# A graph layer with routed experts: index loads on two queues, step links made later, expert rows laid out by partition

**Trace summary.** The page is one execution under the profiler, slowest core; times in us unless marked ns, Lnnn a source line. Parts: engine busy times, 40 slices in busy tenths (PEclk is TensorE's granted clock), DMA queues, the critical chain, the costliest instruction groups (busy, mean ns, idle before and its releaser), DMA issues. The chain is left out here.

```text
span 1103.0 us, 14794 instructions
## 1 busy us (share of the span) xinstructions
PE 810.7 (74%) x3650; PEld 518.8 (47%) x3650; DVE 696.7 (63%) x1806; ACT 503.0 (46%) x1260; POOL 546.4 (50%) x580
## 2 busy tenths in 40 slices
PE   4599448777677787776877873889977349999940
PEld 2356234444444554444544441434445238888830
DVE  7666438878777888778787877952238552222226
ACT  0233566566565675666665730211126234444420
POOL 2011577777777777777777721300000026777620
PEclk9899658989988889899798988889988759999985
DMA  5011664444334344444443310072002112222248
GB/s 174 10 49 49 160 205 109 109 109 109 108 108 109 106 109 109 109 109 109 109 109 108 108 37 0 1 224 93 0 1 81 39 39 72 95 93 96 86 124 263
DMA packets 66296, 105.78 MB, mean 96 GB/s; under 512 B 16281, under 2 KB 49070, under 8 KB 66222
## 3 DMA queue, kind: packets, MB, share of 16 engines
q0 software_dynamic: 25152, 70.42, 22.9%
q1 hardware_dynamic: 41070, 34.50, 9.8%
HBM read 87.94 MB, written 16.93 MB: 95 GB/s over the span
## 5 line engine op out<-in xcount | busy, mean ns | idle before, releaser
L601 POOL DMA_INDIRECT steps_rows<-node_table,plan_step_srcI x416 | 397.1, 955 | 135.5 <-issue 124.6
L971 PE MATMUL steps_psHome<-steps_rows,steps_hotHome 128*128 128x272 f32 x832 | 310.8, 487 | 63.6 <-DVE edges_home L757 33.2
L757 DVE TENSOR_TENSOR edges_home<-edges_home,steps_psHome 128x272 f32 x416 | 179.8, 432 | 97.8 <-PE steps_psHome L971 70.8
L971 PEld LDWEIGHTS steps_psHome<-steps_rows,steps_hotHome 128*128 128x128 f32 x832 | 155.3, 220 | 149.6 <-DVE edges_home L757 82.7
L645 ACT ACTIVATE steps_away<-plan_iota,plan_negRel 128x128 bf16<-128x128 f32 x416 | 132.0, 389 | 0.0
L836 DVE TENSOR_TENSOR steps_rows<-steps_rows,steps_psExp 128x1024 f32<-128x1024 f32 x104 | 126.2, 1214 | 0.3 <-ACT steps_psExp L672 0.3
L1795 POOL DMA_INDIRECT experts_xg<-x_rows,dense_gatherI x54 | 61.2, 1133 | 93.9 <-POOLq L1980 77.8
L680 ACT CAST steps_hotHome<-steps_hot 128x512 f32<-128x512 bf16 x104 | 64.2, 617 | 68.7 <-PE steps_psHome L971 68.7
L1801 POOL DMA_INDIRECT expert_rows<-experts_zo,dense_scatterI x54 | 53.4, 989 | 36.8 <-DVE experts_zo L1860 29.5
L252 PE MATMUL project_psQKV<-nodes_wqkv,project_xnT_ring 128*128 128x512 f32 (+1 forms) x200 | 69.6, 492 | 0.0
L648 ACT ACTIVATE steps_hot<-steps_away 128x512 bf16<-128x512 bf16 x104 | 65.5, 630 | 3.3
(11 more groups left out here) (324 smaller groups left out, 1278.8 us busy)
## 6 DMA issues: line engine op xcount, KB each, us to landing
steps_rows<-node_table,plan_step_srcI POOLq DMA_INDIRECT x416, 2.8
experts_z<-expert_rows SPq DMA_DIRECT2D x12, 512.0 KB, 8.8
node_table<-project_qkv SPq DMA_DIRECT2D x25, 132.0 KB, 1.7
edges_x_rows<-node_table SPq DMA_DIRECT2D x1, 3200.0 KB
edges_x_rows<-in_x_dram SPq DMA_DIRECT2D x1, 3072.0 KB
dense_xN<-in_x_dram SPq DMA_DIRECT2D x1, 3072.0 KB
dense_ew<-in_L_ffn_expert_w_dram SPq DMA_DIRECT2D x4, 768.0 KB
x_rows<-route_x SPq DMA_DIRECT2D x6, 512.0 KB, 2.9
```

Of the source, the lines that this page charges most:

```text
L601: pool.indirect_dma_start(rows[b % RING][:, s, 0:ROW], None, io["table"], bass.IndirectOffsetOnAxis(plan["srcI"][:, b * SB + s:b * SB + s ...
L757: nc.vector.tensor_tensor(h, h, psHome[(k * SB + s) % BANKS][:, 0:HOME], ALU.add).then_inc(home_added, 1)
L971: nc.tensor.matmul(psHome[(k * SB + s) % BANKS][:, 0:HOME], hotHome[:, s // G % 2, s % G, :], rows[k][:, s, :], start=True, stop=True).the ...
```

**Old kernel.**

| what | value |
|---|---|
| time, median of 3 runs | 1104.4 us (1104.38 to 1105.3) |
| the profiled execution: its own time, its span | 1104.72 us, 1103.0 us |
| busy: TensorE, VectorE, ScalarE, GpSimd | 74%, 63%, 46%, 50% |
| granted TensorE clock, mean | 0.873 |
| gathers of the steps (L601, GpSimd) | 416, mean 955 ns, idle before them 124.6 us by their own issue, 11.0 us by TensorE |
| zeros into `home` (L363, GpSimd) | 2.17 to 8.15 us |
| first shift of VectorE beside it (L389) | 3.09 us, lasts 5.10 us |
| gathers, scatters of the experts (L1795, L1801, GpSimd) | 54 of 1133 ns, 54 of 989 ns, about 300 ns between two |
| one full expert tile on the chain of waits (TensorE) | 5.62 us |
| chain of waits at the end | scatter lands, `z` read 5.42 us, additions on VectorE, store |

**Task.**

```python
xn = _layernorm(x)
s = einsum('nhc,nhc->nh', Q(xn), K(xn)) / sqrt(32)
alpha = leaky_relu(s[src] + s[dst], 0.2)          # edges and self loops
a = exp(alpha - segment_max(alpha, dst)[dst]) / denom[dst]
attn = segment_sum(V(xn)[src] * a, dst)
h = batch_norm(xn + attn @ Wo + bo)
x = x + batch_norm(h + relu(h @ W1 + b1) @ W2 + b2)
f = _layernorm(x)
top_w, top_i = top_k(softmax(router(f)), 2)
out = x + sum_k(softmax(top_w)_k * expert[top_i_k](f))
```

**Change tried.** In `plan_steps` the eight loads of one element per edge tile go from SyncE's queue to ScalarE's; the odd 53 rows of x are loaded first, in two pieces of 48 and 5 rows, and the rest of x after them. `home` is zeroed by ScalarE (a copy of a zero) and not by GpSimd. ScalarE copies five of the six selected tables out of PSUM, the sources are selected second, and the arithmetic on the links of the steps stands in `run_steps`, on VectorE behind the edges' masks. The table `expert_rows` is laid out by partition: row p * 25 + j holds node j * 128 + p, so each partition reads four rows of a chunk in one run of 4 KB. `route_nodes` computes these rows. In `run_experts` the chunk of 53 rows is read, added and stored first, in pieces of 48 and 5 rows.

```diff
 # plan_steps, sync
-        (prevI and nextI: 2 x 4 loads of one element of each tile)
+        sp.wait_ge(x_pad, 1)
+        for lo, hi in ((0, NTAIL // 16 * 16), (NTAIL // 16 * 16, NTAIL)):
+            sp.dma_start(xN[lo:hi, NT - 1, :], io["x"][(NT - 1) * P + lo:(NT - 1) * P + hi, :]).then_inc(x_in, 16)
         sp.dma_start(xN[:, 0:NT - 1, :], io["x"][0:(NT - 1) * P, :].rearrange("(j p) d -> p j d", p=P)).then_inc(x_in, 16)
-        sp.wait_ge(x_pad, 1)
-        sp.dma_start(xN[0:NTAIL, NT - 1, :], io["x"][(NT - 1) * P:N, :]).then_inc(x_in, 16)
 # plan_steps, gpsimd
+        nc.gpsimd.memset(zero[:], 0.0).then_inc(zero_ready, 1)
-        nc.gpsimd.memset(home[:], 0.0)
 # plan_steps, scalar
+        act.wait_ge(pads, 4)
+        with nc.allow_non_contiguous_dma(reason="one element of each tile"):
+            for c in range(TCH):
+                lo, hi = max(1, c * TC), min(ET, (c + 1) * TC)
+                act.dma_start(prevI[lo - c * TC:hi - c * TC, c:c + 1], ends[lo - 1:hi - 1, :]).then_inc(idx_in, 16)
+            for c in range(TCH):
+                lo, hi = c * TC, min(ET - 1, (c + 1) * TC)
+                act.dma_start(nextI[0:hi - lo, c:c + 1], starts[lo:hi, :]).then_inc(idx_in, 16)
+        act.wait_ge(zero_ready, 1)
+        nc.scalar.copy(flat, bcast(zero[:, 0:1], [P, (NT + 1) * HOME]))
+        act.wait_ge(selected, 1)
+        nc.scalar.copy(dst[:], psSel[0][:, 0:STEPS]).then_inc(dst_kept, 1)
         act.wait_ge(var_ready, 1)
         nc.scalar.activation(xstd[:], xvar[:], ACT.Sqrt).then_inc(std_ready, 1)
+        act.wait_ge(selected, 3)
+        for n, name in enumerate(("prev", "first", "final")):
+            nc.scalar.copy(plan[name][:], psSel[2][n * 32:n * 32 + HEADS, 0:STEPS])
+        act.wait_ge(selected, 4)
+        nc.scalar.copy(plan["isLast"][:], psSel[3][:, 0:STEPS])
 # plan_steps, vector (behind the variance)
-        c.link(nc.vector.tensor_copy(dst[:], psSel[0][:, 0:STEPS]))
+        dve.wait_ge(selected, 2)
+        c.mark(nc.vector.tensor_copy(plan["srcI"][:], psSel[1][:, 0:STEPS]))
+        dve.wait_ge(dst_kept, 1)
         c.mark(nc.vector.tensor_tensor(plan["negRel"][:], wp128[:], dst[:], ALU.subtract))
-        (the copies of prev, first, final, the arithmetic on link, linked, through, throughBack, isLast, and srcI: 13 operations)
 # plan_steps, tensor
-        for n, (rows, width) in enumerate(((dstF[:, :, 0:P], P), (around[:], 96), (dstF[:, :, 1:P + 1], P), (srcF[:], P))):
+        for n, (rows, width) in enumerate(((dstF[:, :, 0:P], P), (srcF[:], P), (around[:], 96), (dstF[:, :, 1:P + 1], P))):
 # run_steps, vector, behind the loop over the edges' groups
+        c.mark(nc.vector.tensor_tensor(prev[:], first[:], prev[:], ALU.is_equal))
+        c.mark(nc.vector.tensor_tensor(final[:], first[:], final[:], ALU.is_equal))
+        c.mark(nc.vector.tensor_tensor(plan["isLast"][:], dst[:], plan["isLast"][:], ALU.not_equal))
+        c.join()
+        c.link(nc.vector.tensor_tensor(link[:], prev[:], plan["opens"][:], ALU.mult))
+        c.mark(nc.vector.tensor_tensor(prev[:], final[:], link[:], ALU.mult))
+        c.mark(nc.vector.tensor_tensor(first[:, 0:STEPS - 1], final[:, 0:STEPS - 1], link[:, 1:STEPS], ALU.mult))
+        c.mark(nc.vector.memset(first[:, STEPS - 1:STEPS], 0.0))
+        c.mark(nc.vector.tensor_scalar(plan["linked"][:, 0:STEPS], link[:], -1.0, BIG, ALU.add, ALU.mult))
+        c.join()
+        c.mark(nc.vector.tensor_scalar(plan["through"][:], prev[:], -1.0, BIG, ALU.add, ALU.mult))
+        c.mark(nc.vector.tensor_scalar(plan["throughBack"][:, :, ::-1], first[:].rearrange("h (b s) -> h b s", s=SB), -1.0, BIG, ALU.add, ALU.mult))
 # route_nodes, vector
+        c.link(nc.vector.scalar_tensor_tensor(mixed_row[:], owner[:, 0, :], float(NT), owner[:, 1, :], ALU.mult, ALU.add))
+        c.link(nc.vector.scalar_tensor_tensor(row[:], row[:], -float(P), second[:], ALU.add, ALU.add))
+        nc.vector.tensor_scalar(gatherI[:], row[:], 0.0, None, ALU.max)
+        c.mark(nc.vector.scalar_tensor_tensor(mixed_row[:], mixed_row[:], -1.0, empty[:], ALU.add, ALU.add))
+        c.link(nc.vector.tensor_scalar(second[:], second[:], -(P - 1.0) / P, None, ALU.mult))
+        c.link(nc.vector.tensor_tensor(mixed_row[:], mixed_row[:], second[:], ALU.add))
+        nc.vector.tensor_copy(scatterI[:], mixed_row[:])
 # run_experts
+    order = [CHUNKS - 1, *range(CHUNKS - 1)]
+    tail = ((0, NTAIL // 16 * 16), (NTAIL // 16 * 16, NTAIL))
-        for m in range(CHUNKS):
+        for m in order:
+                rows = io["mixed"][k * NT * P:(k + 1) * NT * P, :].rearrange("(p j) d -> p j d", p=P)
-                    sp.dma_start(z[k][:, m * MC:m * MC + MC, :], io["mixed"][lo:lo + W, :].rearrange("(j p) d -> p j d", p=P)).then_inc(z_in[m], 16)
+                    sp.dma_start(z[k][:, m * MC:m * MC + MC, :], rows[:, m * MC:m * MC + MC, :]).then_inc(z_in[m], 16)
-                    sp.dma_start(z[k][0:NTAIL, NT - 1, :], io["mixed"][lo:lo + NTAIL, :]).then_inc(z_in[m], 16)
+                    for lo, hi in tail:
+                        sp.dma_start(z[k][lo:hi, NT - 1, :], rows[lo:hi, NT - 1, :]).then_inc(z_in[m], 16)
-        (stores of chunks 0 to 5, then of the 53 rows)
+        sp.wait_ge(out_ready, 1)
+        for lo, hi in tail:
+            sp.dma_start(io["out"][(NT - 1) * P + lo:(NT - 1) * P + hi, :], xN[lo:hi, NT - 1, :]).then_inc(out_done, 16)
+        for n, m in enumerate(order[1:]):
+            sp.wait_ge(out_ready, n + 2)
+            sp.dma_start(io["out"][m * W:m * W + W, :].rearrange("(j p) d -> p j d", p=P), xN[:, m * MC:m * MC + MC, :]).then_inc(out_done, 16)
```

More of the change, by code:

```diff
@@ L294, in plan_steps @@
     dst = plan["dst"]
[L295 to L301, removed]
+    opens = plan["opens"]
+    zero = a.sb("zero", [P, 1])
     iotaI = a.sb("iotaI", [P, P], I32)
@@ L322, in plan_steps @@
     selected = a.sem("selected")
+    dst_kept = a.sem("dst_kept")
+    zero_ready = a.sem("zero_ready")
     block = a.ctx.enter_context(nc.Block())
@@ L369, in _ @@
     def _(act):
+        act.wait_ge(pads, 4)
+        ends = io["dst"][0:(ET - 1) * P].rearrange("(t e) -> t e", e=P)[:, P - 1:P]
+        starts = io["dst"][ETAIL:E].rearrange("(t e) -> t e", e=P)[:, P - ETAIL:P - ETAIL + 1]
+        with nc.allow_non_contiguous_dma(reason="one element of each tile"):
[5 more added lines that the diff above has]
+                act.dma_start(nextI[0:hi - lo, c:c + 1], starts[lo:hi, :]).then_inc(idx_in, 16)
+        flat = home[:].rearrange("p a d -> p (a d)")
+        act.wait_ge(zero_ready, 1)
+        nc.scalar.copy(flat, bcast(zero[:, 0:1], [P, (NT + 1) * HOME]))
+        act.wait_ge(selected, 1)
+        nc.scalar.copy(dst[:], psSel[0][:, 0:STEPS]).then_inc(dst_kept, 1)
         act.wait_ge(var_ready, 1)
         nc.scalar.activation(xstd[:], xvar[:], ACT.Sqrt).then_inc(std_ready, 1)
+        act.wait_ge(selected, 3)
[3 more added lines that the diff above has]
+        nc.scalar.copy(plan["isLast"][:], psSel[3][:, 0:STEPS])
     @block.vector
@@ L385, in _ @@
         c.mark(nc.vector.memset(plan["linked"][:, STEPS:STEPS + 1], -BIG))
-        c.mark(nc.vector.memset(t2[:, STEPS - 1:STEPS], 0.0))
         c.mark(nc.vector.memset(opens[:, 0:1], 1.0))
@@ L420, in _ @@
         c.mark(nc.vector.tensor_scalar(wp128[:], wp[:], float(P), None, ALU.mult))
-        dve.wait_ge(x_in, 32)
+        dve.wait_ge(x_in, 48)
         for j in range(NT):
@@ L429, in _ @@
         nc.vector.tensor_scalar(xvar[:], meanvar[:, :, 1], EPS, None, ALU.add).then_inc(var_ready, 1)
-        dve.wait_ge(selected, 1)
-        c.link(nc.vector.tensor_copy(dst[:], psSel[0][:, 0:STEPS]))
+        dve.wait_ge(selected, 2)
+        c.mark(nc.vector.tensor_copy(plan["srcI"][:], psSel[1][:, 0:STEPS]))
+        dve.wait_ge(dst_kept, 1)
         c.mark(nc.vector.tensor_tensor(plan["negRel"][:], wp128[:], dst[:], ALU.subtract))
[L434 to L453, removed]
         dve.wait_ge(std_ready, 1)
@@ L743, in _ @@
             c.mark(nc.vector.tensor_scalar(plan["edge"][:, members[0]:members[-1] + 1, 1:P], differs[:, k, 0:n, 0:P - 1], -BIG, None, ALU.mult))
+        prev, first, final, link = (plan[n] for n in ("prev", "first", "final", "link"))
+        c.mark(nc.vector.tensor_tensor(prev[:], first[:], prev[:], ALU.is_equal))
[10 more added lines that the diff above has]
+        c.mark(nc.vector.tensor_scalar(plan["throughBack"][:, :, ::-1], first[:].rearrange("h (b s) -> h b s", s=SB), -1.0, BIG, ALU.add, ALU.mult))
         dve.wait_ge(edge_ready, len(groups))
@@ L1356, in route_nodes @@
     row = a.sb("row", [P, SLOTC])
+    mixed_row = a.sb("mixed_row", [P, SLOTC])
     empty = a.sb("empty", [P, SLOTC])
@@ L1433, in _ @@
         nc.gpsimd.iota(stepsI[:], pattern=[[P, EMAX]], base=0, channel_multiplier=0).then_inc(iotas, 1)
-        nc.gpsimd.iota(spareI[:], pattern=[[P, SLOTC]], base=(2 * NT + 1) * P, channel_multiplier=1).then_inc(iotas, 1)
```

(25 more changed lines are left out.)

**Outcome.** The kernel now needs 1.2% less time.

The changed kernel takes 1090.37 us (median of 4 runs, 1089.15 to 1094.14) beside 1104.85 us: a ratio of 0.9878, 95% interval 0.9862 to 0.9894, or 11.7 to 15.2 us off. The execution that the profile shows took 1094.14 us by its own time, the longest of the four, with a span of 1092.4 us: its trace shows 10.6 us of the gain and not 14.5.

A forecast was written before the change was run, and what follows sets the result against it. Planning was taken as bound by VectorE behind the load of x, the step loop as paced by the gathers. Planning 8.4 plus end 6.2 minus routing 0.6 gave 14.0 us off: 1090.5 us, range 1086 to 1096.

The forecast's parts named there:

- Planning: First stage: earlier x and work taken off VectorE close it near 31.7 us, saving 8.4 us.
- Free where it went: Step loop: moved arithmetic, about 4.7 us, lands behind the edges, where VectorE idles 12.36 us before the first scan.
- What closes planning: End of planning: x about 2.7 us earlier, variance at 29.2, then ScalarE's four table copies, about 2.3 us, close near 31.7.
- Routing: Routing stage: three small operations more cost about 0.6 us on the path.
- The end: After the last addition: odd rows first, so an ordinary 512 KB store comes last, landing 2.9 us after issue; 6.2 us off.
- The layout by partition: Expert reads: longer runs per partition roughly pay for the four small loads ahead of them.
- The way to slower: Expert tiles: scatters 25 KB apart cost GpSimd 0.6 us more each, passing TensorE by 1.0; 1114 us; slower 0.03.

**Why the prediction was right, and where its parts were off.**

The prediction said 1090.5 us, 14.0 us off, and 1090.37 came. Two causes make the outcome. VectorE's copies and arithmetic on the steps' tables left the path of planning: with them put back into planning and everything else changed the kernel took 1095.5 us, 5.1 more. And the last store no longer lags: the span ends 3.31 us after the last addition, 9.63 before, and with the new end and routing alone, on the old planning, the kernel took 1098.4 us beside 1103.94.

That the sum came within 0.2 us is luck. By the traces planning brought 6.05 to 7.62 us where 8.4 were foreseen, the end 6.69 for 6.2, and routing cost 0.6: 12.1 to 13.7 us in all. The measured 14.5 has an interval of 11.7 to 15.2 us, which holds all of these.

- **Planning: right in its cause, too large in size.** In four executions with the changed planning the projection started at 32.76 to 34.33 us, 40.38 before. With copies and arithmetic back on VectorE, and the rest of the change in place, it began at 37.35, since the 8.5 us between variance and projection were there again. What the copies, now on ScalarE, and the arithmetic, now in the step loop, are worth one by one was not tried.
- **Free where it went: right.** The prediction had put the moved arithmetic into VectorE's wait of 12.36 us before the first scan. Behind the edges' masks the moved operations ran from 127.13 to 131.67 us, and VectorE then idled 8.35 us until the scores reached it. The first scan came 5.50 us earlier than before.
- **What closes planning: the step that failed.** The prediction had x land 2.7 us earlier by the second queue, x bind the stage, and ScalarE's copies behind it close it at 31.7 us. The statistics on x did start about when foreseen (18.88 to 19.80 us for 19.1; 21.80 before), but x no longer ended any wait: VectorE came to them from its own work on the indices, and did so with the arithmetic back, too (18.79). In all four executions ScalarE's last copy waited 1.1 to 1.3 us for TensorE's last selection, and ended at 32.5 to 34.0 us. The selections wait for the indices. The eight small loads, issued by 6.1 to 6.4 us on ScalarE's queue beside the load of x, landed 4 to 5 us later, at 10.4 to 11.4; behind nothing but other indices, on SyncE's queue, they had been issued by 8.08 and were there by 9.38. With these loads back on SyncE's queue the kernel took 1090.55 us, the same: indices at 9.33, x at 20.95, projection at 33.70. So the second queue brought 3.0 us with copies and arithmetic left in planning (the odd rows of x first in two pieces count in this: without the second queue they had x 0.85 us earlier), and nothing that was measured with them moved, because a third chain, indices to selections, then closes the stage.
- **The small loads beside the load of x.** The mean busy share of the DMA engines was 0.95 from 7.0 to 11.4 us, while the small loads and x were under way together, and 0.14 from 6.3 to 9.3 us in the kernel before. The page "DMA: Bandwidth & Descriptors" of the Trainium skill (section "Issuing engines are not separate DMA queues") says that DMAs started by different engines run on the same DMA engines and interleave, so that a second issuing engine saves issue time alone. The trace agrees: the last small load was issued 1.7 us earlier and landed 1 to 2 us later.
- **The zeroing on ScalarE.** VectorE's first shift took 0.31 us in place of 5.10 beside GpSimd's zeroing. That gained nothing: even with the small loads on the old queue VectorE then waited 4.90 us for the indices and cast them at 9.33, as before at 9.38.
- **Routing: right by its own rows.** 0.6 foreseen for three more operations; from the copy of the slots' owners to the cast of `scatterI` VectorE took 1.85 us, 1.25 before. The stretch from routing's start to the first expert gather doesn't show it clear of spread: 79.23 us before, 79.13 to 79.87 in the six executions with the new rows.
- **The end: right in size, half right in its reason.** 6.2 us foreseen, 6.69 in the trace. It is not that a 512 KB store now comes last: with the odd rows stored last but in pieces of 48 and 5 rows the span ended 3.02 us after the last addition and the time was 1090.36 us. In one piece of 53 rows, read and stored last, it ended 7.12 us after it and the time was 1092.05 us.
- **Why 53 rows in one piece are slow.** Behind the last addition the DMA share was 0.07, about one engine of sixteen, for 5.6 us in the kernel before and for 4.4 us with the odd rows last in one piece; in two pieces no such stretch is left. At that engine's 24 GB/s the store's 53 KB take an estimated 2.3 us. The other 3.3 and 2.1 us it spent on transfers issued earlier; the two reads of 53 rows in one piece ahead of the stores are the likely ones, but no run cut the reads or the store alone. The page "DMA: Bandwidth & Descriptors" of the Trainium skill (section "Why a DMA increments its semaphore by 16 and not by 1") says that a DMA runs on the largest number of engines, at most 16, that divides the slowest dimension of both its sides. By that rule 53, a prime, runs on one engine, 48 rows on 16 and 5 on 5. The traces agree: a share of 0.07 behind the store in one piece, and a wait of SyncE of 6.4 us for it and of 1.7 us for 48 and 5 rows.
- **Why the kernel before was slower still.** The kernel before lagged 2.5 us more than the run with the odd rows last in one piece: the stretch of one engine was 1.2 us longer there, and it began 3.2 us after the last addition and not 1.9, behind six large stores issued back to back from 1083.95 on. The reads in runs of 1 KB, which held the queue until then, don't slow the end by themselves: with the old layout back and the odd rows first in two pieces the span ended 3.7 us after the last addition. The two together were not tried.
- **The layout by partition.** Taken as about neutral, and neutral as far as can be measured: with the old layout 1089.22 us, the intervals overlapping. Its runs of 4 KB cut the issue of twelve reads from 13.61 to 5.82 us and the wait for the first addition to a full chunk by 0.9 us, against the 0.6 us of the three operations in routing.
- **The way to slower did not come.** The prediction feared that scatters into rows 25 KB apart would take 0.6 us longer each and let GpSimd pass TensorE; they took 992 ns on average, 989 before.

The profiled execution lies 3.4 to 5.0 us above the other three runs. Stages that the change doesn't touch spread over executions: the step loop from the first scan to the merge took 529.6 to 532.0 us in the seven other executions profiled. Half a microsecond between whole stages of one trace is therefore no proof of anything here; the verdicts above rest on differences of 2 us and more, on which wait ended last, or on the rows of the operations themselves.

**What to carry to other kernels.**

Before adding up gains within a stage, list every chain that ends in it: each cut that is right by itself exposes the next chain. The earlier x was worth 3.0 us by itself, and nothing that could be measured once the arithmetic had moved. Work that another stage's idle engine can do is moved best behind a wait that stays longer than the work. Look at the transfers at the end of a kernel by the number of rows in them: small odd pieces cost 4.1 us more in the trace than the same rows in two pieces (1.7 us in the median times, whose intervals overlap), with the same layout and order around them.

**What the runs showed of the hardware that I had not expected.**

Loads of one element per tile, on a queue of their own, landed about 5 us after their last issue when a load of 3 MB was issued on another queue meanwhile (6.38 to 11.44 us), and within 1.3 us of it when that load came behind them (8.08 to 9.38). Reads in runs of 4 KB left the issuing queue sooner than reads in runs of 1 KB: 5.82 against 13.61 us for twelve reads of 512 KB. Behind a store of 53 rows in one piece about one of sixteen DMA engines was busy, at 24 GB/s, while the others had nothing to do (share 0.07); with 48 and 5 rows the share was 0.62 in the last 2.9 us.
